# Float32 gates spread by 32-row products, and idle products ahead of them

**Trace summary.** One profiled execution on the slowest core, in us unless ns is written; L12 is line 12 of the kernel. 1 busy time (PEld: TensorE's weight loads), 2 busy tenths in 40 slices (PEclk: granted clock), 3 DMA queues, 4 the chain that ended last, 5 costly groups with the idle time before them and its releaser, 6 DMA issues.

```text
span 75.7 us, 1509 instructions
## 1 busy us (share of the span) xinstructions
PE 61.9 (82%) x581; PEld 39.5 (52%) x581; DVE 41.2 (54%) x118; ACT 35.0 (46%) x96; POOL 10.4 (14%) x22
## 2 busy tenths in 40 slices
PE   4999999999999279595798390999999079999960
PEld 3777554495665064265696280774887053423310
DVE  0004588894303874286899980000799972746660
ACT  1519999699524053949259480219424542000000
POOL 7489970000000000000000000000070000000000
PEclk9999999999999999999999999569999955569999
DMA  0899000000000000000000000000000000000003
GB/s 5 250 407 344 18 0 0 0 0 4 9 0 0 0 0 0 0 0 0 9 4 0 0 9 0 9 0 0 0 0 0 0 0 0 0 0 0 0 25 114
DMA packets 1270, 2.28 MB, mean 30 GB/s; under 512 B 144, under 2 KB 784, under 8 KB 1264
## 3 DMA queue, kind: packets, MB, share of 16 engines
q1 hardware_dynamic: 976, 1.36, 5.5%
q10 hardware_dynamic: 288, 0.84, 2.8%
HBM read 1.94 MB, written 0.26 MB: 29 GB/s over the span
## 4 chain that ended last, share of the span: by engine, by line
PE 62%; DVE 21%; ACT 8%; issue 6%; POOL 0%; DVEq 0%; ACTq 0%; POOLq 0%
PE bank L333 9%; PE bank L520 9%; PE bank L356 6%; PE bank L346 5%; PE bank L506 5%; PE bank L301 4%; ACT q L711 4%; PE bank L453 2%; PE bank L395 2%; PE bank L313 2%; ACT ln_log L695 2%; PE bank L401 2%; DVE prob L950 2%; PE bank L314 2%; PE bank L514 2%
## 5 line engine op out<-in xcount | busy, mean ns | idle before, releaser
L1073 DVE TENSOR_TENSOR gated<-bank,copied 128x256 f32<-128x256 f32 x16 | 6.2, 421 | 4.7 <-PE bank L506 4.7
L655 ACT ACTIVATE prob<-bank,neg_max 128x256 f32<-128x256 f32 x16 | 7.4, 478 | 0.9 <-DVE neg_max L838 0.9
L333 PE MATMUL bank<-k,q 128*128 128x512 f32 x16 | 7.6, 597 | 0.0
L280 POOL TENSOR_TENSOR tok<-projected,tok 128x256 f32<-128x256 f32 x2 | 1.4, 725 | 44.3 <-ACT projected L736 44.3
L520 PE MATMUL bank<-gated,pack_fourth 128*32 128x256 f32 x32 | 7.3, 444 | 0.0
L838 DVE TENSOR_REDUCE neg_max<-bank 128x2 f32<-128x512 f32 x8 | 5.5, 692 | 1.8 <-PE bank L333 1.8
L905 DVE SCALAR_TENSOR_TENSOR ln_out<-bank,center_proj,ln_rstd 128x256 f32<-128x256 f32 x2 | 1.0, 483 | 8.3 <-ACT ln_rstd L698 8.3
L356 PE MATMUL bank<-prob_t,v 128*32 128x256 f32 x32 | 5.1, 384 | 0.0
L647 ACT ACTIVATE k<-bank,pack_first 32x256 f32<-32x256 f32 x8 | 3.7, 466 | 2.5 <-PE bank L313 2.4
L506 PE MATMUL bank<-gate_t,pack_fifth 96*128 96x256 bf16 x16 | 4.3, 354 | 0.5 <-ACT gate_t L745 0.5
L828 DVE TENSOR_SCALAR q<-bank,pack_first 128x256 f32<-128x256 f32 x2 | 1.0, 484 | 6.6 <-PE bank L314 6.6
(11 more groups left out here) (124 smaller groups left out, 122.0 us busy)
## 6 DMA issues: line engine op xcount, KB each, us to landing
pack_third<-in_pack_third ACTq DMA_DIRECT2D x1, 624.0 KB, 4.8
pack_second<-in_pack_second SPq DMA_DIRECT2D x1, 337.0 KB, 5.4
pack_fourth<-in_pack_fourth SPq DMA_DIRECT2D x1, 288.0 KB, 5.8
x_in<-in_x SPq DMA_DIRECT2D x2, 128.0 KB, 3.5
out_tokens<-result SPq DMA_DIRECT2D x2, 128.0 KB, 1.7
pack_first<-in_pack_first ACTq DMA_DIRECT2D x1, 196.0 KB, 3.2
pack_fifth<-in_pack_fifth SPq DMA_DIRECT2D x1, 192.0 KB, 5.6
```

Source lines behind the costliest of these rows:

```text
L333: mm(bank[g][:, SCORE0_BANK[i], :], q0[g][:, half * P:(half + 1) * P], k0[g][:, 2 * two:2 * two + 2, :], start=True, stop=True).then_inc(s ...
L655: act.activation(prob0[g][:, half, b, :], bank[g][:, SCORE0_BANK[i], j * T:(j + 1) * T], ACT.Exp, bias=neg_max0[g][:, half, b:b + 1], accu ...
L1073: v.tensor_tensor(gated[g][:, i, :], bank[g][:, SPREAD_BANK[i % len(SPREAD_BANK)], 0:T], copied[g][:, i // CHUNKS, :], ALU.mult).then_inc( ...
```

**Old kernel.**

| what | value |
|---|---|
| time, median of 3 runs | 73.33 us (72.14, 73.33, 76.82) |
| span of the profiled execution | 75.7 us (its own time isn't listed apart from the three) |
| TensorE matmul busy | 61.9 us (82%), 581 instructions |
| TensorE weight loads busy | 39.5 us |
| VectorE busy | 41.2 us (54%), 118 instructions |
| ScalarE busy | 35.0 us (46%) |
| chain that ended last | TensorE 62%, VectorE 21%, ScalarE 8% |

**Task.**

```python
def _L1_ffn_ref(x, router_w, router_b, expert_w, expert_b):
    B, N, D, C, E, K = (8, 2048, 32, 32, 8, 2)
    router_probs = jax.nn.softmax(x @ router_w + router_b, axis=-1)
    top_p, top_i = jax.lax.top_k(router_probs, K)
    top_p = top_p / jnp.sum(top_p, axis=-1, keepdims=True)
    expert_out = jnp.einsum('bnd,edc->bnec', x, expert_w) + expert_b
    gathered = jnp.take_along_axis(expert_out, top_i[..., None], axis=2)
    return jnp.einsum('bnk,bnkc->bnc', top_p, gathered)
...
    x = _L0_conv_ref(x, ...)
    t = _to_tokens(x)
    t = t + _L1_attn_ref(_ln_t(t), ...)
    t = t + _L1_ffn_ref(_ln_t(t), ...)
```

**Patch.** The gates stay float32. A token's eight gates lie in a row of 32, the rest of which is zero, and the turned gates have 32 rows for each image. The spreads and the token copies are products over the 32 rows of one image; the constants for them are smaller. Four images' spreads go to banks 1, 2, 3 and 1, both chunks of an image side by side, and VectorE gates 512 columns at once. The products of two images alternate, an image being a strip of 32 output columns. The bias is one float32 product. The copies of a second pair of images use the same banks as those of the first. The idle products ahead of the gates become 4 and 16 instead of 1.

```diff
-        SPREAD_BANK = [1, 2, 3]
-        COPY_BANK = [1, 0]
+        SPREAD_BANK = [1, 2, 3, 1]
+        COPY_BANKS = (0, 1)
...
-            for n in range(PARTS):
-                pool.tensor_copy(bias_parts[n][:], rest).then_inc(bias_split, 1)
...
+            for g in range(GROUPS):
+                pool.memset(gate[g][:], 0.0).then_inc(gate_zeroed, 1)
...
             def turn_gates(g):
                 pe.wait_ge(gate_ready, g + 1)
                 pe.wait_ge(tok_ready[1], g + 1)
-                if g == 0:
-                    pe.wait_ge(ident_bf_ready, 1)
-                turned = bank[g][0:PARTS * GATES, GATE_T_BANK, :].bitcast(BF16)
                 for half in range(HALVES):
-                    last = nc.tensor.transpose(turned[:, half * P:(half + 1) * P], gate_parts[g][:, half, :, :],
-                                               ident_bf[:])
+                    last = nc.tensor.transpose(bank[g][:, GATE_T_BANK, half * P:(half + 1) * P],
+                                               gate[g][:, half * GB:(half + 1) * GB, :], ident)
                 last.then_inc(gate_t_done, 1)
 
             def copy(g, n):
 
                 if g == 0 and n == 0:
                     pe.wait_ge(loaded["fourth"], 16)
+                if n == 1:
+                    pe.wait_ge(copied_ready[g], 1)
                 for j in range(2):
-                    last = mm(bank[g][:, COPY_BANK[n], j * T:(j + 1) * T], copies[:, 2 * n + j, :], ln_out[1][g][:],
+                    rows = slice((2 * n + j) * C, (2 * n + j + 1) * C)
+                    last = mm(bank[g][:, COPY_BANKS[j], 0:T], copies[rows, :], ln_out[1][g][rows, :],
                               start=True, stop=True)
                 last.then_inc(copy_done[g], 1)
 
-            def gates(g, i):
-
-
-                if i == 0:
+            def spread_gates(g, first, last_b):
+
+                if first == 0:
                     pe.wait_ge(gate_t_ready, g + 1)
                     pe.wait_ge(copied_ready[g], 2)
                     if g == 0:
                         pe.wait_ge(loaded["fifth"], 16)
-                if i >= len(SPREAD_BANK):
-
-                    pe.wait_ge(gated_ready[g], i + 1 - len(SPREAD_BANK))
-                mm(bank[g][:, SPREAD_BANK[i % len(SPREAD_BANK)], 0:T], spread[:, i, :], gate_t[g][:], start=True,
-                   stop=True).then_inc(spread_done[g], 1)
+                else:
+                    pe.wait_ge(gated_ready[g], 1)
+                for k in range(CHUNKS):
+                    for b in range(first, last_b + 1):
+                        rows = slice(b * C, (b + 1) * C)
+                        spread_b = mm(bank[g][:, SPREAD_BANK[b], k * T:(k + 1) * T], spread[rows, k, :],
+                                      gate_t[g][rows, :], start=True, stop=True)
+                        if k == CHUNKS - 1:
+                            spread_b.then_inc(spread_done[g], 1)
 
             def expert_bias(g):
 
                 if g == 0:
-                    pe.wait_ge(bias_split, 2 * PARTS - 1)
-                for n in range(PARTS):
-                    mm(bank[g][:, EXPERT_BANK, 0:T], bias_parts[n][:], gate_t[g][:], start=(n == 0), stop=False)
-
-            def expert(g, i):
-
-                pe.wait_ge(gated_ready[g], i + 1)
-                b, k = i // CHUNKS, i % CHUNKS
-                last = mm(bank[g][b * C:(b + 1) * C, EXPERT_BANK, 0:T], expert_w[:, k, :], gated[g][:, i, :],
-                          start=False, stop=(k == CHUNKS - 1))
-                if i == PRODUCTS - 1:
+                    pe.wait_ge(loaded["third"], 16)
+                mm(bank[g][:, EXPERT_BANK, 0:T], expert_b, gate_t[g][:], start=True, stop=False)
+
+            def experts(g, first):
+
+                pe.wait_ge(gated_ready[g], first + 2)
+                for k in range(CHUNKS):
+                    for b in range(first, first + 2):
+                        last = mm(bank[g][b * C:(b + 1) * C, EXPERT_BANK, 0:T], expert_w[:, k, :],
+                                  gated[g][:, b * CHUNKS + k, :], start=False, stop=(k == CHUNKS - 1))
+                if first + 2 == GB:
                     last.then_inc(experts_done, 1)
 
 
...
             route(1)
             copy(0, 0)
             copy(1, 0)
-            fill(0, 1)
+            fill(0, 4)
+            copy(0, 1)
             copy(1, 1)
-            copy(0, 1)
+            fill(0, 16)
             turn_gates(0)
-            gates(0, 0)
-            gates(0, 1)
+            spread_gates(0, 0, 2)
             expert_bias(0)
             turn_gates(1)
-            gates(0, 2)
-            expert(0, 0)
-            gates(1, 0)
-            gates(0, 3)
-            gates(0, 4)
-            gates(1, 1)
-            gates(1, 2)
+            spread_gates(0, 3, 3)
+            spread_gates(1, 0, 2)
             expert_bias(1)
-            expert(1, 0)
-            gates(1, 3)
-            expert(0, 2)
-            expert(0, 1)
-            gates(0, 5)
-            expert(0, 3)
-            gates(0, 6)
-            gates(1, 4)
-            expert(1, 1)
-            expert(0, 4)
-            expert(1, 2)
-            gates(1, 5)
-            gates(0, 7)
-            expert(1, 3)
-            gates(1, 6)
-            expert(0, 6)
-            expert(1, 4)
-            expert(0, 7)
-            expert(0, 5)
-            gates(1, 7)
-            for i in range(5, 8):
-                expert(1, i)
+            experts(0, 0)
+            spread_gates(1, 3, 3)
+            experts(0, 2)
+            experts(1, 0)
+            experts(1, 2)
...
             def turned_gates(g):
                 act.wait_ge(gate_t_done, g + 1)
-                act.activation(gate_t[g][:], bank[g][0:PARTS * GATES, GATE_T_BANK, :].bitcast(BF16)[:, 0:T],
-                               ACT.Copy).then_inc(gate_t_ready, 1)
+                act.activation(gate_t[g][:], bank[g][:, GATE_T_BANK, 0:T], ACT.Copy).then_inc(gate_t_ready, 1)
 
             def copied_tokens(g, n):
                 act.wait_ge(copy_done[g], n + 1)
-                act.activation(copied[g][:, 2 * n:2 * n + 2, :], bank[g][:, COPY_BANK[n], :], ACT.Copy)\
+                act.activation(copied[g][:, 2 * n:2 * n + 2, :], bank[g][:, COPY_BANKS[0]:COPY_BANKS[1] + 1, 0:T],
+                               ACT.Copy)\
                     .then_inc(copied_ready[g], 1)
 
 
...
             ln_rsqrt(1, 1)
             projected1(1)
             second_share(0)
+            copied_tokens(0, 0)
+            second_share(1)
             copied_tokens(1, 0)
-            second_share(1)
             copied_tokens(0, 1)
-            copied_tokens(0, 0)
+            copied_tokens(1, 1)
             turned_gates(0)
-            copied_tokens(1, 1)
             turned_gates(1)
...
             def share_sum(g):
                 after(g, "share_first")
                 after(g, "share_second")
-                link(g, v.tensor_tensor(gate[g][:], share1[g][:], share2[g][:], ALU.add), "share_sum")
-
-            def gate_high(g):
-
-                link(g, v.tensor_tensor(gate_parts[g][:, :, 0, :], by_half(share1, g), by_half(share2, g), ALU.add),
-                     "gate_high")
-
-            def gate_rest_of(g):
-                after(g, "share_sum")
-                after(g, "gate_high")
-                link(g, v.tensor_tensor(gate_rest[g][:], by_half(gate, g), gate_parts[g][:, :, 0, :], ALU.subtract),
-                     "gate_rest")
-
-            def gate_middle(g):
-
-                link(g, v.tensor_tensor(gate_parts[g][:, :, 1, :], by_half(gate, g), gate_parts[g][:, :, 0, :],
-                                        ALU.subtract), "gate_middle")
-
-            def gate_low(g):
-                after(g, "gate_rest")
-                after(g, "gate_middle")
-                v.tensor_tensor(gate_parts[g][:, :, 2, :], gate_rest[g][:], gate_parts[g][:, :, 1, :],
-                                ALU.subtract).then_inc(gate_ready, 1)
-
-            def apply_gate(g, i):
-                dve.wait_ge(copied_ready[g], i // CHUNKS // 2 + 1)
-                dve.wait_ge(spread_done[g], i + 1)
-                v.tensor_tensor(gated[g][:, i, :], bank[g][:, SPREAD_BANK[i % len(SPREAD_BANK)], 0:T],
-                                copied[g][:, i // CHUNKS, :], ALU.mult).then_inc(gated_ready[g], 1)
+                dve.wait_ge(gate_zeroed, g + 1)
+                v.tensor_tensor(gate[g][:, :, 0:EXPERTS], share1[g][:], share2[g][:], ALU.add).then_inc(gate_ready, 1)
+
+            def apply_gate(g, b):
+                dve.wait_ge(copied_ready[g], b // 2 + 1)
+                dve.wait_ge(spread_done[g], b + 1)
+                shape = [P, CHUNKS, T]
+                v.tensor_tensor(gated[g][:, b * CHUNKS:(b + 1) * CHUNKS, :],
+                                bank[g][:, SPREAD_BANK[b], :].rearrange("p (k t) -> p k t", k=CHUNKS),
+                                copied[g][:, b, :].unsqueeze(1).broadcast_to(shape), ALU.mult)\
+                    .then_inc(gated_ready[g], 1)
 
```

(66 more changed lines are left out.)

**Forecast.** TensorE was taken to bound the kernel from the gates on. Its terms, 61.8 + 0.8 + 4 + 4 + 2 = 72.6 us of work plus about 1 us of waits, ended at about 73.6 us; likeliest 73.8 us, range 71.8 to 76.0.

**After the run.** Run time went up by 2.3%.

The changed kernel is slower: the ratio to the kernel before is 1.023, with a 95% interval of 1.014 to 1.033. The medians of 20 runs each are 76.77 us (73.92 to 85.19) against 73.89 us (72.14 to 76.82). The ratio goes by each kernel's fast executions alone, those within 1.5% of its fastest (two of the changed kernel's 20), and the medians by all of them (their ratio is 1.039), so they differ. The changed kernel also scatters far more, so its typical execution lost more than 2.3%.

A forecast was written before the change was run, and what follows sets the result against it.

The forecast's parts named there:

- in exchange the clock should stay at 1.00: TensorE behind the idle products: clock at 1.00 where it was 0.50 from 61 to about 67 us.
- the second copies wait for ScalarE: Ahead of the gates on TensorE: the second copies wait for ScalarE to free their banks, ending at about 60.0 us.
- A half clock kept through them: Case against a faster kernel: the clock stays at half through the idle products ahead of the gates, costing 2 us more.
- the half clock of one trace of before: From the gates on, the kernel before pays for a half clock after an idle stretch, 0.50 from 61 to about 67 us.
- Copies over 6.1 us behind the last normalisation: Ahead of the gates on TensorE: the second copies end at about 60.0 us.
- Spreads 4 us with overlap: Behind the turned gates: 16 float32 products of two passes take about 4 us if different 32-row strips overlap.
- Gatings 0.69 us each: On VectorE behind the spreads: each of eight 512-column gatings needs 0.69 us.
- Last gating behind the first result: Near the end on VectorE: the last gating stands behind the first result, which waits for TensorE; waits about 1 us.
- the end of the idle products: Ahead of the turned gates on TensorE: 16 idle products end near 61.8 us, the gates being turned 1.3 us later.
- the expert products: Behind the spreads on TensorE: with columns alternating, 0.25 us each, 4 us in all.
- Without overlap of the strips: Spreads behind the turned gates run one after another, 7.7 us; the kernel then ends 2 to 3 us later.
- The eight VectorE operations that split the gates: Ahead of the turned gates: removing these small operations is not worth much, as TensorE gets something new ahead of the gates.

**Why the prediction missed the slowdown.**

The forecast was no clear change, likeliest 73.8 us against 73.33 us before (a ratio of 1.006), with nearly even chances of "within 2%" and "slower". Measured was a ratio of 1.023 (1.014 to 1.033), which put on 73.33 us is 75.0 us, inside the range of 71.8 to 76.0; the median of 76.77 us lies above it. The middle of the forecast rested on a clock that stayed at full, and that was wrong.

**The main cause.** The copies of the changed kernel go through two banks in two turns, so TensorE waits for ScalarE twice, 1.15 and 0.63 us in the profiled execution, just ahead of the gates. The clock falls to half there, or within 0.7 us behind these copies. The 16 idle products that follow then take 2.9 to 3.6 us instead of 1.8 to 1.9, and the gates, ready 3.5 to 4.8 us before TensorE turns them, wait for them: from the last normalisation to the first turned gates it is 9.4 to 10.5 us instead of 6.9. About 1.5 us of that isn't the clock: with copies over full rows, where the clock stayed at 1.00, it was 8.45 us. The other 1.0 to 2.1 us come with the half clock. Two measurements in opposite directions show it. The new copies with their waits alone, put into the kernel before, made it slower by a ratio of 1.037 (1.023 to 1.051). And the changed kernel with the same 20 idle products moved into the two waits, nothing else touched, took 73.36 us where the changed kernel took 79.52 us on the same chip; the clock then stayed at full speed from the copies to the end of the work. Of the difference between their two traces 4.0 us lie behind the last normalisation and 2.8 us ahead of it, where nothing was edited, so the move itself is worth about 4 us.

**The step that failed** was "in exchange the clock should stay at 1.00", the forecast that 16 idle products ahead of the turned gates keep TensorE at full clock through spreads and experts. In the changed kernel's traces the clock was at 0.50 for 3.5 or 6.9 us, over the idle products themselves. I did reckon that the second copies wait for ScalarE, but only as a delay, not as idle time that brings the clock down before the idle products begin. A half clock kept through them, 2 us more, was named in the prediction, but only as what speaks against a faster kernel. Added to the likeliest time it gives 75.8 us, still inside the range. It was the ordinary case: all six traces that have the new copies, with at most 4 idle products ahead of their waits, show the half clock in the tail, and the three with full-row copies and 16 idle products behind them don't.

**What the changed kernel gets for it.** Behind the turned gates it does save: 10.40 us to the end against 12.74 us in the trace of before, since its clock is mostly at full by then. But before pays that only when its own clock falls there, which isn't always: its fastest run on one chip, 70.89 us, had a mean clock of 1.00. A mean of 0.976 or so leaves room for one half clock of 3.5 us; over the three chips of the experiments 13 of 22 executions of the kernel before had 0.97 or more, against 2 of 28 of the changed kernel and none of 4 of the kernel before with the new copies. The prediction took the half clock of one trace of before for what before always pays. At full clock the old bfloat16 chain takes 9.83 us there and the new float32 one 10.35 us, so behind the turned gates the new arithmetic costs 0.5 us. The gates themselves are ready 1.3 us earlier, but the copies and their waits keep TensorE from using that: with the idle products moved into the waits, the stretch from the last normalisation to the end was 16.9 us, against 16.8 us in the kernel before with 16 idle products and full clock.

**The sizes.** Copies over 6.1 us behind the last normalisation: 6.0 measured in the changed kernel's first trace. Spreads 4 us with overlap: 3.9 us. Gatings 0.69 us each: 0.68. Last gating behind the first result: so in the chain. These held. Too small was the end of the idle products, expected 7.9 us behind the normalisation (61.8 less 53.89): 8.9 us in the first trace, 10.1 in another. Too large were the expert products, forecast at 4 us: they took 3.2 us, as the products of four images on different strips of output columns overlap as well. So it is luck that the sum came out: it had 19.7 us from the last normalisation to the end, and the first trace has 19.8 us, with the idle products ending 1.0 us too late and the rest 0.9 us shorter than forecast. In the two other traces of the changed kernel it is 20.9 us. Without overlap of the strips the prediction had 2 to 3 us more; with full-row spreads the stretch took 3.2 us more. The eight VectorE operations that split the gates gained nothing, but not because they were worth little: in the trace of before TensorE waited 1.72 us for the last of them.

```profile
60.47 0.31 PE L482 MATMUL bank<-ident_bf,gate_parts 128*96 128x128 bf16 x2 [1.72 <-DVE gate_parts L1067]
```

In the changed kernel VectorE is done 3.5 us or more before TensorE turns the gates, so their removal is hidden.

**The removal of the 16 idle products** would have been the obvious repair, and isn't shown to be one: 77.45 us against 79.77 us, ranges overlapping, and the fastest execution was 76.36 us against 75.74 us. The half clock then lasted 10.3 us over spreads and experts. On clock and activity: the Trainium skill, "TensorE: Matmul & The Clock Gate", section "What's actually happening", says that the throttled state is the default and that activity releases it. The traces agree in kind: full clock when the waits were filled, half when they weren't.

**What stays open.** The stretch from the last normalisation to the end explains 3.1 to 4.1 us against a kernel before at full clock there, and 0.1 to 1.2 us against the trace of before, whose clock fell there too. Several runs of the changed kernel took over 80 us, up to 85.19, at mean clocks down to 0.80; no trace of such a run was taken. Two of its three traces have a further half clock of 6.9 us far upstream, from about 45 us on, in code where TensorE's program is unchanged. The trace of before has one of 3.5 us (47.2 to 50.7 us), and so has the changed kernel with full-row spreads (44.7 to 48.2 us); the other seven traces have none there. Whether the change makes those more likely or chance did wasn't settled. Nor is it shown how much idle time it takes: the two waits, 1.15 to 1.48 us and then 0.19 to 0.63 us, were followed by a fall in all six traces with the new copies while a single stop of 1.3 to 1.7 us upstream passed without one in five traces. That the idle time, and not something else about the waits, lets the clock fall rests on the one run in which idle products filled them.

**What to carry to other kernels.**

Idle products have to stand where TensorE is idle. Here, put into the waits, they kept the clock at full; put behind them, they were themselves run at half clock and held up what followed. And in the kernel before, 16 of them in a gap that was free cost and gained nothing clear (72.84 against 72.14 us). So when a change makes TensorE's work shorter or splits it by waits on another engine, add up the idle time that it makes ahead of the next dense stage, and don't assume that a filler later on repairs it. And before two spans are compared, compare a point up to which both programs are the same; here 3.7 us of difference lay before it.

**What the runs showed of the hardware that I had not expected.**

Products over different 32-row strips do overlap, and weight loads don't take it back: 12 passes over three strips (a float32 product shows as two passes) took 1.14 to 1.20 us, 0.10 us each, against 2.86 us, 0.24 each, for the same passes over full rows. Passes of one strip alone don't gain: the four of the fourth image took 1.06 us, 0.27 each. The Trainium skill, "TensorEngine Tiling (Array Packing)", section "Key Properties", says that tiles operate independently; the trace agrees for different strips. Strips of output columns overlap too: 8 passes of expert products over two strips took 1.06 us, 0.13 each, and 16 over four strips hardly more, 0.07 each.

```profile
64.23 1.06 PE L507 MATMUL bank<-gated,pack_fourth 128*32 128x256 f32 x8
66.27 1.08 PE L507 MATMUL bank<-gated,pack_fourth 128*32 128x256 f32 x16
```

The clock fell behind short idle times: 1.16 us, with a half clock from 0.2 us behind it, in one trace of the changed kernel; two of 1.15 and 0.63 us in another. Elsewhere single stops of 1.3 to 1.7 us passed without a fall, in five traces; in the trace of before it fell within a stop of 2.0 us. A fall lasted about 3.5, 6.9 or 10.3 us in these traces, though TensorE was busy for most of it: in the trace of before 6.44 of the 6.80 us from 60.9 to 67.7 us, all at 0.50. In the changed kernel without its 16 idle products TensorE was busy without a break from 60 to 69.8 us, and the clock was 0.50 all that time.

```profile
60.90:67.70 6.80, 6.44 (x25) 0.50 0.00 0
```

And in eight of the eleven traces TensorE stops for 1.0 to 2.0 us upstream, always with 115 of the attention's 128 small products done and 13 to go; in three it doesn't stop. The page lists nothing that it waited for. One line of the waits and one of the page, both of the kernel before:

```profile
PE bank L453 <- issue: 2.0, 1, 2.0
```

```profile
q8 instruction: 4, 0.07, 0.3%
```

The second is a queue that brought instructions, in packets of 0.07/4 MB. The Trainium skill, "Runtime: NRT & Kernel Launch", section "Instruction fetch mechanics", says that an engine's instructions are refilled in blocks of 16 KiB while it runs; the packets' size agrees, but that the stop is such a refill was not tested. The stop, there or not, makes 1.0 to 2.0 us of the difference between two executions.
